# Linear layer, statistics, latents and values in one stage, bias as a TensorE product, last stage reordered

**Trace summary.** How to read it: one execution, slowest core, us unless ns; L and a number is a source line. 1 busy time by engine, 2 the same in 40 slices (tenths; PEclk the granted TensorE clock), 3 DMA queues, 4 the chain that set the end, 5 groups by cost and what they waited for, 6 DMA issues and landing times. The chain is left out here.

```text
span 2325.2 us, 32248 instructions
## 1 busy us (share of the span) xinstructions
PE 1858.0 (80%) x10805; PEld 829.2 (36%) x10805; DVE 1655.8 (71%) x2688; ACT 1316.2 (57%) x2681; POOL 438.4 (19%) x568
## 2 busy tenths in 40 slices
PE   0663739999999999969475477774799999999975
PEld 0453402222222222246354452221344444444435
DVE  5895669999999999543797339995466666666625
ACT  1542527888888888834442525552356566565642
POOL 2002740000000000011000329994000000000002
PEclk9776858999999999979777568985889999999987
DMA  1000140101010010020000104444524343433221
GB/s 50 1 1 27 40 98 17 33 20 33 20 29 24 20 32 20 7 55 1 1 0 1 34 7 156 156 152 142 138 73 122 105 123 106 119 98 118 75 50 36
DMA packets 81485, 135.88 MB, mean 58 GB/s; under 512 B 16696, under 2 KB 66254, under 8 KB 73632
## 3 DMA queue, kind: packets, MB, share of 16 engines
q1 hardware_dynamic: 77772, 132.56, 19.6%
q10 hardware_dynamic: 3552, 1.32, 0.3%
HBM read 88.44 MB, written 45.38 MB: 58 GB/s over the span
## 5 line engine op out<-in xcount | busy, mean ns | idle before, releaser
L1392 ACT ACTIVATE p_probs<-banks 128x512 f32<-128x512 f32 (+3 forms) x1792 | 875.2, 554 | 331.8 <-PE banks L1293 320.9
L1293 PE MATMUL banks<-p_q,p_k 51*128 51x512 bf16 (+8 forms) x2560 | 709.1, 353 | 18.3 <-ACT p_probs L1392 6.8
L1349 DVE TENSOR_REDUCE p_rowmax<-banks 128x1 f32<-128x1024 f32 x512 | 602.3, 1219 | 49.7 <-PE banks L1269 36.2
L1269 PE MATMUL banks<-p_k,p_q 48*128 48x512 bf16 (+4 forms) x1792 | 527.6, 370 | 81.1 <-DMA p_k<-second_k_parts 32.1
L1353 DVE CUSTOM_DVE_ANT_0 p_masked_scores<-banks,p_unmasked 128x896 f32<-128x896 f32 (+7 forms) x512 | 380.5, 757 | 245.7 <-issue 191.1
L1311 PE MATMUL banks<-p_probs,p_v 128*32 128x512 f32 (+3 forms) x3584 | 432.3, 559 | 6.1 <-ACT p_outs L1362 5.4
L1293 PEld LDWEIGHTS banks<-p_q,p_k 51*128 51x128 bf16 (+2 forms) x2560 | 232.6, 97 | 505.6 <-ACT p_probs L1392 330.0
L1269 PEld LDWEIGHTS banks<-p_k,p_q 48*128 48x128 bf16 (+1 forms) x1792 | 130.0, 96 | 229.7 <-DVE p_rowmax L1349 70.1
L744 DVE TENSOR_TENSOR p_parts<-p_rest,p_parts 128x512 bf16<-128x512 f32 x96 | 134.5, 1401 | 21.7 <-ACT p_parts L764 19.4
L773 POOL TENSOR_TENSOR p_whole<-p_rot 128x512 f32<-128x512 f32 x80 | 128.4, 1605 | 35.2 <-DVE p_rot L736 28.8
L1227 POOL CAST p_rm_parts<-p_rowmax 128x16 bf16<-128x16 f32 x64 | 12.7, 198 | 606.8 <-DVE p_rowmax L1349 604.6
(11 more groups left out here) (206 smaller groups left out, 2069.3 us busy)
## 6 DMA issues: line engine op xcount, KB each, us to landing
p_q<-second_q_parts SPq DMA_DIRECT2D x96, 320.0 KB
p_k<-second_k_parts SPq DMA_DIRECT2D x96, 320.0 KB
second_k_parts<-p_parts SPq DMA_DIRECT2D x32, 384.0 KB, 2.5
second_q_parts<-p_parts SPq DMA_DIRECT2D x32, 384.0 KB, 2.5
attention_out<-p_outs SPq DMA_DIRECT2D x256, 18.0 KB
p_k<-first_k_parts SPq DMA_DIRECT2D x64, 64.0 KB
p_rows<-attention_out SPq DMA_DIRECT2D x32, 128.0 KB, 4.5
first_k_parts<-p_parts SPq DMA_DIRECT2D x32, 96.0 KB, 1.9
```

Source lines behind the costliest of these rows:

```text
L1269: last = nc.tensor.matmul(big[:, find_bank(i, n) + half, 0:w], operand(qe, s, 0, j, r, q0, q0 + P), operand(ke, s, 0, j, r, c0, c0 + w), s ...
L1293: last = nc.tensor.matmul(big[:, score_bank(slot), c0 - half * BANK:BANK], operand(ke, s, c, j, r, kt * P, (kt + 1) * P), operand(qe, s, c ...
L1349: nc.vector.tensor_reduce(rowmax[:, x, at:at + 1], src[:, 0:w], AX.X, ALU.max, negate=True).then_inc(found, FOUND)
L1392: nc.scalar.activation(probs[:, n % PROBS, heads[u % HG], c0:BANK], big[:, score_bank(slot), c0:BANK], ACT.Exp, scale=scale).then_inc(exp_ ...
```

**Old kernel.**

| what | value |
|---|---|
| median of 3 runs | 2327.27 us |
| the profiled execution's own time | 2326.98 us |
| its span in the profile | 2325.2 us |
| busy share: TensorE, VectorE, ScalarE, GpSimd | 80%, 71%, 57%, 19% |
| mean granted clock of TensorE | 0.882 |

**Computes.**

```python
x = x + 0.5 * _L1_ffn_ref(_layernorm(x), W, b, lora_down, lora_up, down_aux, up_aux)
x = x + _L1_attn_ref(_layernorm(x), W_kv, g_kv, W_kdec, W_vdec, W_q, W_qdec, W_krope, W_qrope, W_o)
x = x + 0.5 * _L1_ffn_ref(_layernorm(x), W, b, lora_down, lora_up, down_aux, up_aux)

def _L1_ffn_ref(h, W, b, ...):        # one linear layer: h @ (W + up_aux@lora_up@lora_down@down_aux).T + b
def _L1_attn_ref(x, ...):
    kv_c = x @ W_kv                                                     # latents, rank 32
    kv_c = kv_c * rsqrt(mean(kv_c * kv_c, -1) + EPS) * g_kv
    v = heads(kv_c @ W_vdec)                                            # values
    k_content = heads(kv_c @ W_kdec); k_rope = heads(x @ W_krope); q = ...(x @ W_q) @ W_qdec, W_qrope
```

**Change tried.** Three parts. `lora_linear` and `second_prepare` become one stage, `lora_and_second_prepare`, with no barrier inside until the values are made and with the order of each engine written out batch by batch; the statistics before and after the linear layer are part of it. The bias is a product of a row of ones with the bias row (four times over, 512 wide), accumulated in the same bank as the layer, in this stage and in the last; GpSimd adds no bias any more, and the buffer of half the bias goes. The copy from `xn_t2` to `xn_t` and the second eviction of `kv_t` go: ScalarE writes the kept tile directly. In the last stage the order on TensorE and VectorE is staggered.

```diff
-        lora_half_b = sb("lora_half_b", [P, D])
+        ones_1 = sb("ones_1", [1, P])
+        lora_b4 = sb("lora_b4", [1, BANK])
...
 # second_out_and_lora, TensorE
                         def make(b):
                             pe.wait_ge(copied, b + 1)
                             wait(pe, added, b)
+                            for h in range(2):
+                                nc.tensor.matmul(bank(MADE + h), ones_1[:], lora_b4[:], start=True, stop=False)
                             for k in range(TB):
                                 last = nc.tensor.matmul(big[:, MADE + k // 4, (k % 4) * D:(k % 4 + 1) * D],
-                                                        xn_t[:, b % 2, k * P:(k + 1) * P], weff[:], start=True, stop=True)
+                                                        xn_t[:, b % 2, k * P:(k + 1) * P], weff[:], start=False,
+                                                        stop=(k % 4 == 3))
                             last.then_inc(made, 1)
-                        for b in range(2):
+                        for b in range(B):
                             out.spread(pe, b)
                             out.project(pe, b)
-                        for b in range(B):
-                            turn(b)
-                            if b + 2 < B:
-                                out.spread(pe, b + 2)
-                                out.project(pe, b + 2)
-                            make(b)
+                            if b >= 2:
+                                turn(b - 2)
+                            if b >= 3:
+                                make(b - 3)
+                        turn(2)
+                        make(1)
+                        turn(3)
+                        make(2)
+                        make(3)
 # second_out_and_lora, VectorE (what goes: see the kernel before)
                         out.invert(dve, 0)
                         out.invert(dve, 1)
                         out.normalize(dve, 0)
+                        for b in range(B):
+                            if b + 2 < B:
+                                out.invert(dve, b + 2)
                             out.add(dve, b)
                             mid.moments(dve, b)
+                            if b + 1 < B:
+                                out.normalize(dve, b + 1)
+                            if b >= 3:
+                                add(b - 3)
                             mid.offset(dve, b)
-                            add(b - 2)
-                        for b in range(B - 2, B):
+                        for b in range(1, B):
                             add(b)
 # second_out_and_lora, GpSimd
                         for b in range(B):
                             mid.power(pool, b)
-                            if b:
-                                bias(b - 1)
-                        bias(B - 1)
...
-        def lora_linear():
-        def second_prepare():
+        def lora_and_second_prepare():
+                before = Statistics(ph + "before", xs)
+                after = Statistics(ph + "after", xs)
+                X_TURN, MADE, Y_TURN, LATENT = 0, 2, 4, 6
+                KV_TURN, VALUES = X_TURN, MADE
 # ScalarE
+                        normalize_x(0)
+                        act.wait_ge(weights_ready, 1)
+                        nc.scalar.copy(q_rope[:].rearrange("p a g d -> p (a g d)"), banks(4, 6)).then_inc(
+                        nc.scalar.copy(q_content[:], bank(6, D)).then_inc(weights_copied, 1)
+                        normalize_x(1)
+                        copy_x(0)
+                        normalize_x(2)
+                        copy_x(1)
+                        normalize_x(3)
+                        normalize_y(0)
+                        copy_x(2)
+                        normalize_y(1)
+                        copy_y(0)
+                        copy_x(3)
+                        normalize_y(2)
+                        copy_y(1)
+                        copy_kv(0)
+                        normalize_y(3)
+                        copy_y(2)
+                        copy_kv(1)
+                        copy_y(3)
+                        copy_kv(2)
+                        copy_kv(3)
 # TensorE, after the query weights; make(b) is that of the last stage, with the two bias products
+                        turn_x(0)
+                        turn_x(1)
+                        make(0)
+                        turn_x(2)
+                        make(1)
+                        pe.wait_ge(weights_copied, 2)
+                        turn_y(0)
+                        turn_x(3)
+                        make(2)
+                        pe.wait_ge(weights_in, 16 * (len(loads) - QUERY_LOADS))
+                        turn_y(1)
+                        latent(0)
+                        make(3)
+                        turn_y(2)
+                        latent(1)
+                        pe.wait_ge(xn_copied, B)
+                        turn_kv(0)
+                        turn_y(3)
+                        latent(2)
+                        turn_kv(1)
+                        pe.wait_ge(added, B)
+                        values(0)
+                        latent(3)
+                        turn_kv(2)
+                        values(1)
+                        turn_kv(3)
+                        values(2)
+                        values(3)
 # VectorE; add(b) adds the layer to xs and takes the moments of the sum; squares(b) copies the
 # latents, squares and reduces them, one step waiting for the other
+                        before.moments(dve, 0)
+                        before.moments(dve, 1)
+                        before.offset(dve, 0)
+                        before.moments(dve, 2)
+                        before.offset(dve, 1)
+                        before.moments(dve, 3)
+                        before.offset(dve, 2)
+                        add(0)
+                        before.offset(dve, 3)
+                        add(1)
+                        after.offset(dve, 0)
+                        add(2)
+                        after.offset(dve, 1)
+                        squares(0)
+                        add(3)
+                        after.offset(dve, 2)
+                        scale_kv(0)
+                        squares(1)
+                        after.offset(dve, 3)
+                        scale_kv(1)
+                        squares(2)
+                        copy_values(0)
+                        scale_kv(2)
+                        squares(3)
+                        copy_values(1)
+                        scale_kv(3)
+                        copy_values(2)
+                        copy_values(3)
```

More of the change, by code:

```diff
@@ L330, in build @@
             lora_w = lb("lora_w", [P, D])
-            lora_b = lb("lora_b", [P, D])
             lora_down_t = lb("lora_down_t", [100, 4])
@@ L1757, in _ @@
-                        bias(B - 1)
-        def lora_linear():
[L1762 to L1826, removed]
-                        with pool.Fori(0, B // 2) as bb:
-                            for s in range(2):
-                                hold(pool, normed, (bb * 2 + s + 1) * TB)
-                                x8 = xs[:, bass.ds((bb * 2 + s) * TB, TB), :]
-                                nc.gpsimd.tensor_tensor(x8, x8, lora_half_b[:].unsqueeze(1).to_broadcast(
-                                    [P, TB, D]), ALU.add).then_inc(bias_added, 1)
@@ L1884, in second_prepare, with rows_of, turn_tiles @@
                 value_copied = sem(ph + "value_copied")
-                with nc.Block() as block:
+                X_TURN, MADE, Y_TURN, LATENT = 0, 2, 4, 6
+                KV_TURN, VALUES = X_TURN, MADE
+                KV_STEPS = 4
+                def rows_of(b):
+                    return slice(b * TB, (b + 1) * TB)
+                def turn_tiles(at, src):
+                    for k in range(TB):
+                        last = nc.tensor.transpose(big[:, at + k // 4, (k % 4) * P:(k % 4 + 1) * P],
+                                                   src[:, k * D:(k + 1) * D], ident[:])
+                    return last
@@ new lines, in normalize_tiles, with _ @@
+                def normalize_tiles(dst, b, done):
+                    for k in range(TB):
+                        tile = b * TB + k
+                        nc.scalar.activation(dst[:, k * D:(k + 1) * D], xs[:, tile, :], ACT.Identity,
+                                             bias=shift[:, tile:tile + 1], scale=rstd[:, tile:tile + 1]).then_inc(done, 1)
+                with nc.Block() as block:
+                    @block.sync
+                    def _(sp):
+                        for dst, source in loads[:QUERY_LOADS]:
+                            sp.dma_start(dst, source).then_inc(query_weights_in, 16)
+                        for dst, source in loads[QUERY_LOADS:]:
+                            sp.dma_start(dst, source).then_inc(weights_in, 16)
+                        sp.wait_ge(weights_in, 16 * (len(loads) - QUERY_LOADS))
```

(145 more changed lines are left out.)

131 lines of the change are left out of this document (33 added, 98 removed).

**Predicted.** Around the linear layer, barriers and one-step-at-a-time passes were taken to set the time, with no engine full. 2327.3 - 13 (fused stage) - 2 (last stage) = 2312 us, between 2303 and 2322.

**Outcome.** New time over old: 1.0061, so slower.

The changed kernel takes 2340.24 us (median of 5 runs, 2337.55 to 2343.3) against 2326.04 us for the kernel before (5 runs, the three behind the median given ahead of the prediction among them, 2321.57 to 2329.0): a ratio of 1.0061, 95% interval 1.0045 to 1.0077. It is slower by 14 us. The forecast was 2312 us.

A forecast was written before the change was run, and what follows sets the result against it.

The forecast's parts named there:

- No engine is full; barriers and one-step-at-a-time passes set the time.: Around the linear layer: 109.7 us from first statistics to last value copy, VectorE and ScalarE each busy under half.
- At full clock the values end about 92 us after the stage begins, at half clock about 100; 10 to 18 us go, I take 13.: Fused stage: new order laid out by hand, TensorE and hand-offs setting the pace; 13 us taken for a clock about 0.5.
- the figure for half clock: Fused stage: end of the values about 100 us after the stage begins, with TensorE at half clock.
- the hand layout: Fused stage: new order laid out with measured row durations, bias products included; about 92 us full clock, 100 half clock.
- Each of eight batches pays 1.9 to 3.75 us for the bias.: Both stages: two 512-column bias products per batch add 1.9 to 3.75 us of TensorE.
- A GpSimd addition holds the shift; 6.6 us go.: Last stage: shift beside a GpSimd bias addition takes 2.29 us; removing that addition saves 6.6 us over three times.
- The last stage ends 2 us earlier.: Last stage: shift savings and staggering, against four pairs of bias products on nearly continuous TensorE, leave perhaps 2 us.
- The named way to the other side: Both stages: half clock, bias 3.75 us per batch, last loses up to 10, fused gains 6: about 2331 us; slower 0.04.

The follow-up runs named there:

- both edits: Changed kernel with second-statistics shift moved behind its own batch's add, and bias products over 128 rows of 1/128: 2306.52 us, ratio 0.9889 to the kernel before.

**Why the prediction was wrong.**

**The main cause.** The fused stage took 122.7 us where the two stages before took 109.7, because one short instruction of each batch stood in the wrong place of VectorE's order. The shift of a batch's second statistics (0.16 us, the offset that ScalarE needs to normalize the batch) came behind the next batch's add (that of the last batch behind other work of VectorE), and TensorE had the transposes that need it ahead of the products of the batch after. So TensorE, VectorE and ScalarE worked in turn, 20.8 us for a batch. With the four shifts moved forward, and nothing else, the stage took 101.4 us and the kernel 2317.48 us, 0.9942 of the kernel before: 28 us back, where the loss was 14.

**The second cause.** The bias was made as a product of one row with one row. In the last stage the granted clock was 1.00 in such products and 0.53 to 0.59 in the full products behind them, although TensorE had no rest between the two. In the three other kernels with such products these full products took from 2.05 to 3.66 us for 16 instructions: three batches of twelve kept the full clock. With the same products made over 128 rows the clock stayed at 1.00, the last stage took 56.8 instead of 64.4 us, and the kernel 2327.59 us, 0.9984 of the kernel before: 18 us back, by itself as much as the loss. Zeros in 127 rows of one of the two operands did not change that (2327.08 us). The granted clock of the fused stage was 0.53, and 0.63 with both edits. The Trainium skill, "TensorE: Matmul & The Clock Gate", Part 1, "What's actually happening", has the clock gate follow how busy the engine has recently been, with half rate as the default. Busy time alone does not tell it in the trace of the changed kernel: TensorE was busy for all of both windows around a change from bias to layer (1.80 of 1.80 us, 3.00 of 3.00), and the clock fell from 1.00 to 0.57.

Point by point:

- "No engine is full; barriers and one-step-at-a-time passes set the time." Right: the two edits together take 40 us from the changed kernel, 28.8 of 122.7 in the fused stage, with the same number of products.
- "At full clock the values end about 92 us after the stage begins, at half clock about 100; 10 to 18 us go, I take 13." This is the step that failed. It took 13.1 us more instead. The clock was as low as feared (0.53 in the stage), and still the stage lay 23 us above the figure for half clock. That figure took TensorE and the hand-offs as the pace and had no room for the loop: 3.78 us for the bias, 3.78 for the layer, 1.94 and 3.46 for transposes and latents came one after the other with the steps of VectorE and ScalarE. The prediction gives no chain behind its two figures, so where the hand layout lost the wait of the shift stays open. With the shifts moved, and so the loop gone, the stage took 101.4 us, close to the 100; with the bias over 128 rows too, 93.9.
- "Each of eight batches pays 1.9 to 3.75 us for the bias." Right in size: 3.78 three times and 1.98 once in the fused stage, 1.95 to 1.98 in the last. What it missed is the clock of the products behind them. Its price came from products 64 rows deep, which could not show this. Leaving them out of the fused stage took 16 us from it, where they had taken 13.3.
- "A GpSimd addition holds the shift; 6.6 us go." The shift did fall, from 2.29 to 0.17 us, three times, 6.4 us. The Trainium skill, "GPSIMD Engine Reference", section 8, "Key points", says that GpSimd shares its SBUF interfaces with VectorE and contends with its instructions that have two SBUF inputs; the shift is one, and both traces agree.
- "The last stage ends 2 us earlier." It took 64.44 us against 64.40, and the kernel before with the new last stage alone gave a ratio of 0.9997. The term missing was the clock: with the bias over 128 rows the stage took 56.8 us, 7.6 less than before. What shift and order brought went into the bias products and into the layer's products at half clock, 3.28 to 3.50 us for 16 instead of the 1.95 that they took behind products of 128 rows.
- The named way to the other side, "the clock stays at half level in both stages, the last stage loses up to 10 us and the fused one gains only 6", got the low clock right for the fused stage (0.53; 0.66 in the last) and the cost wrong in both: the last one lost nothing and the fused one lost 13.

About 2.7 us of the difference between the two traces lie between the stages, in code that was not changed; over the profiles of all runs that stretch took 875.5 to 879.6 us, and its spread stays unexplained. Whether the products of the values, 32 rows deep, keep the clock low to the end of the fused stage (3.75 to 3.78 us for 16 of them, even with both edits) was not tried; in the kernel before 32 of them once took 4.58 us, so they did not always.

**What to carry to other kernels.**

When stages are fused and the order of each engine is written by hand, follow one batch round all engines and ask of each short hand-over instruction what long one stands ahead of it: a 0.16 us shift behind the wrong add cost more than all that the fusion saved (21.3 us of the stage came back with it). A product of one row (a bias from a row of ones) can be dear beyond its own time, as the full products behind it may run at half clock; filling the other rows cost nothing here. A forecast of a fused stage should be laid out as that chain, at each clock, with what every step waits for.

**What the runs showed of the hardware.**

- Behind products of one row the granted clock of the changed kernel fell from 1.00 to between 0.53 and 0.59 within TensorE's own continuous work. In four kernels, 13 of 16 batches behind such products took 2.56 to 3.66 us; three took 2.05, each behind a pair within which the clock had just risen; behind products of the same columns over 128 rows all 12 took 1.95, also with 127 rows of the ones matrix at zero.
- A pair of 512-column float32 products takes the same time over one row as over 128: 1.95 to 1.98 us in the last stage of the changed kernel against 1.88 to 1.96 with 128 rows, at full clock.
- The same instructions of the last stage took 61.2, 62.9 and 64.4 us in three kernels that differed only in the fused stage ahead of it.
